# Seven more identity products on TensorE in an attention and feed-forward kernel: two in the gap before attention, five in the last stretch

## The chip, the cores and the metric

The kernel runs on one core of a Trainium2 chip. The metric is device time in microseconds (us) for one execution of the whole program, from first to last. Time before: 474.38 us, the median of three runs (474.07 to 474.48).

## What is computed

The input `x` has 8 sequences of 128 tokens with 256 features. The reference adds two blocks to it, one after the other:

```python
x = x + attn_ref(cond_ref(x, ...), ...)    # a projection with an adapter, then a gated recurrence over 32 heads,
                                           # layer norm, output projection
x = x + ffn_ref(cond2_ref(x, ...), ...)    # windowed attention with a paged cache, then two quantised linear layers
```

Only the second block matters here. Per sequence, attention takes the softmax of the scores over 256 keys, weights the values and projects with `Wo`. The feed-forward part quantises its input per row to 8 bits, multiplies with `w1` quantised to -1, 0 and 1, takes the exact gelu, quantises again and multiplies with `w2`:

```python
h = _bitlinear(x, w1)                      # 256 -> 1024
h = jax.nn.gelu(h, approximate=False)
out = _bitlinear(h, w2)                    # 1024 -> 256
```

## The kernel before, in words

The program is written engine by engine. Every engine has its own list of instructions in an order that is fixed by hand, and semaphores (`wait_ge`, `then_inc`) tie them together. TensorE (PE) multiplies, VectorE (DVE) and ScalarE (ACT) read its results from the eight PSUM banks, GpSimd (POOL) gathers cache rows, and SyncE (SP) issues the plain transfers.

The first and longest part (up to about 335 us) is the recurrence. Then comes the output projection with the keys, values and queries of the second block. Between this and attention lies **the gap** (about 368 to 377 us): DVE and ACT normalise the queries of sequences 4 to 7, DVE makes eight masks, and the rows of keys and values come back from a scratch tensor by gather. PE has no work of the computation there. It runs products that nothing reads, with the helper `awake`: the identity matrix is the stationary operand and columns of the constant tensor `con` are the moving one, in f32. The profile shows each such f32 product as two passes, that is two records of MATMUL.

```python
def awake(cols, at=0):                                   # L1695
    nc.tensor.matmul(bank[:, at, 0:cols], ident, con[:, 0:cols], start=True, stop=True)   # L1697
awake(512)                                               # L1699
for m in range(QL, B):                                   # four products, each behind a mean square
    pe.wait_ge(s_qmsq, m - QL + 1); awake(512)
for n in (1, 3, 5, 7):                                   # four products, each behind a mask
    pe.wait_ge(s_mask, n); awake(256)
awake(256)
```

After it, `keys(0)` transposes the first keys (L1719), and one loop over the eight sequences n runs scores, softmax, the transposes of the probabilities (L1771), the weighted values (L1833), the output of attention (L1779) and, one to three sequences behind, the feed-forward steps.

**The last stretch** begins when the loop is over. PE's order is then: `attention_out(7)`, `ffn_output(5)` (L1851, 8 products), `ffn_input(7)` (L1755, two f16 transposes of the quantised input, waits for `s_xq` from DVE L1333), `hidden(7)` (L1790, four products of 512 columns into banks 5 and 6, waits for ACT L869), `rounded(6)` (L1802, eight f16 transposes of quantised gelu values), `ffn_output(6)`, first half (L1851, 4 products, waits for ACT L855), `rounded_half(7, 0)` and `(7, 1)` (L1812, four transposes each, wait for the halves that DVE L1413 rounds), `ffn_output(6)`, second half (4 products), and `ffn_output(7)` (8 products, wait for ACT L893 and, from the fifth on, for DVE L1465). ACT takes the gelu of sequence 7 in two halves (L884), then L855 and L893. DVE takes the maxima of the halves (L1404), makes the scale (L1407 to L1384), rounds (L1413) and ends with `finished(6)` and `finished(7)` (L1436), which add the residual. Each finished sequence is written out by a transfer that SP issues (L431). Bank 3 is free in this stretch: scores stood there until DVE had read those of sequence 7, and `ffn_output(7)` writes it last.

Of the kernel before, what the change touches and what calls it, by code (L numbers as in the profile page):

```python
# [95 lines left out]
def build(nc, d, out):  # L96
    ctx = ExitStack()
    with ctx:
# [228 lines left out]
        def low_half(words, c):  # L327

            return words.bitcast(F16).rearrange("p (n u) -> p n u", u=2)[:, c * P:(c + 1) * P, 0]
# [29 lines left out]
        def output_bank(m):  # L359

            return bank[:, 7, 2 * T:4 * T] if m < B - 3 else bank[:, m - B + 4, 0:DM]
# [1108 lines left out]
        def _(pe):  # L1470
# [224 lines left out]
            def awake(cols, at=0):  # L1695

                nc.tensor.matmul(bank[:, at, 0:cols], ident, con[:, 0:cols], start=True, stop=True)  # L1697

            awake(512)  # L1699
            for m in range(QL, B):  # L1700
                pe.wait_ge(s_qmsq, m - QL + 1)
                awake(512)
# [48 lines left out]
            def ffn_input(m):  # L1751

                pe.wait_ge(s_xq, m + 1)
                for k in range(KD):
                    last = nc.tensor.transpose(bank[:, 7, k * 64:(k + 1) * 64].bitcast(F16), low_half(xq[m % 4], k), ident16[:])  # L1755
                last.then_inc(s_xt, 1)
# [18 lines left out]
            def attention_out(m):  # L1775

                pe.wait_ge(s_o, m + 1)
                for e in range(2):
                    last = nc.tensor.matmul(bank[:, 7, 0:DM], oT[:, m % 2, e, :], woT[:, e, :], start=e == 0, stop=e == 1)  # L1779
                last.then_inc(s_ao, 1)  # L1780

            def hidden(m):

                pe.wait_ge(s_xte, m + 1)
                pe.wait_ge(s_pte, 4 * min(m + 2, B))
                if m == B - 1:
                    pe.wait_ge(s_gelu, m)
                for c in range(2):
                    for k in range(KD):
                        last = nc.tensor.matmul(bank[:, 5 + c, :], xqT[:, m % 2, k, :], w1q[:, k, c * 512:(c + 1) * 512],  # L1790
                                                start=k == 0, stop=k == KD - 1)
                    if c or m == B - 1:
                        last.then_inc(s_h, 1)

            def rounded(m):

                pe.wait_ge(s_gq, m + 1)
                pe.wait_ge(s_kte, min(m + 4, B))
                if m:
                    pe.wait_ge(s_gte, m)  # L1800
                for c in range(FFT):
                    last = nc.tensor.transpose(bank[:, 0, :][:, c * 64:(c + 1) * 64].bitcast(F16),  # L1802
                                               low_half(gq[m % 2], c), ident16[:])
                last.then_inc(s_gt, 1)

            def rounded_half(m, half):

                pe.wait_ge(s_gq, m + 1 + half)
                pe.wait_ge(s_max, 8 * B)
                pe.wait_ge(s_gte, m)  # L1810
                for c in range(FFT // 2):
                    last = nc.tensor.transpose(bank[:, 4 - 4 * half, c * 64:(c + 1) * 64].bitcast(F16),  # L1812
                                               low_half(gq[m % 2], half * FFT // 2 + c), ident16[:])
                last.then_inc(s_gt, 1)
# [24 lines left out]
            def ffn_output(m, c0=0, c1=FFT):  # L1839

                pe.wait_ge(s_gte, m + 1)
                if m < B - 3:
                    pe.wait_ge(s_o, m + 3)
                    if m:
                        pe.wait_ge(s_fin, m)
                else:
                    pe.wait_ge(s_max, 8 * B)
                for c in range(c0, c1):
                    if m == B - 1 and c == FFT // 2:
                        pe.wait_ge(s_gtl, 1)  # L1850
                    last = nc.tensor.matmul(output_bank(m), gqT[:, m % 2, c * P:(c + 1) * P], w2q[:, c, :],  # L1851
                                            start=c == 0, stop=c == FFT - 1)
                if c1 == FFT:
                    last.then_inc(s_f, 1)
# [23 lines left out]
                    weighted(n)  # L1878
            attention_out(B - 1)
            ffn_output(B - 3)  # L1880
            ffn_input(B - 1)
            hidden(B - 1)
            rounded(B - 2)
            ffn_output(B - 2, 0, FFT // 2)
            rounded_half(B - 1, 0)
            rounded_half(B - 1, 1)
# [70 lines left out]
```

## Time and profile before

| what | value |
| --- | --- |
| median of the runs | 474.38 us (474.07 to 474.48) |
| the profiled execution's own time | 474.1 us |
| its span, first to last instruction | 472.2 us |
| mean granted TensorE clock | 0.993 |
| busy: PE, DVE, ACT, POOL | 445.4, 346.0, 240.9, 137.3 us |

The span is 1.9 us shorter than the time of the same execution. A granted clock of 1.00 is 2.4 GHz, and 0.50 is 1.2 GHz. All times inside the execution are counted from the start of its span. In a timeline, PE's records run on until a product has left the array, so two records in a row overlap by a little. PE's rate is read from the starts, not from the lengths.

### The profile page before, as it was taken

To read this page: it belongs to the slowest core of one execution; us is meant where nothing else is said; L and a number is where in the kernel's file an instruction comes from. 1 tells how busy PE (TensorE), PEld (TensorE's weight loads), DVE (VectorE), ACT (ScalarE), POOL (GpSimd) and SP (SyncE) were. 2 spreads that over 40 slices of the span, in tenths; PEclk is the share of its full clock that TensorE was granted. 3 is DMA by queue.
4 is the path that set the end of the run, shared out by engine and by line. 5 is a ranking of instruction groups with operands and counts; after the bars stand their busy time and mean duration, and the time that the engine had idled before them with its cause. 6 is when DMAs were issued, how large, how long until landed. Compare 5 with 4: busy or idle time off the path is not lost.

```text
span 472.2 us, 9219 instructions
## 1 busy us (share of the span) xinstructions
PE 445.4 (94%) x3293; PEld 354.2 (75%) x3300; DVE 346.0 (73%) x722; ACT 240.9 (51%) x450; POOL 137.3 (29%) x150
## 2 busy tenths in 40 slices
PE   6999999999999999999999999989999997888775
PEld 2578878888888888788788788878888555665453
DVE  1488794985976877958948947954565778899875
ACT  1363554454444634635544535323145478999963
POOL 1776522512403303303304100726331485000000
PEclk9999999999999999999999999999999999999997
DMA  6657224424424522532422100811100111000001
GB/s 227 252 128 239 93 96 89 103 75 89 125 75 77 123 89 50 128 98 79 130 80 59 42 1 1 311 47 47 56 12 12 48 38 54 2 17 21 13 11 35
DMA packets 27050, 38.63 MB, mean 82 GB/s; under 512 B 3013, under 2 KB 22985, under 8 KB 26640
## 3 DMA queue, kind: packets, MB, share of 16 engines
q1 hardware_dynamic: 25616, 35.98, 25.8%
q0 software_dynamic: 1408, 2.33, 1.8%
q8 instruction: 14, 0.23, 0.2%
q14 instruction: 12, 0.10, 0.1%
HBM read 36.96 MB, written 2.23 MB: 83 GB/s over the span
## 4 chain that ended last, share of the span: by engine, by line
PE 80%; ACT 11%; DVE 4%; issue 3%; DMA 1%; POOL 0%; SPq 0%; DVEq 0%; ACTq 0%
PE bank L1613 9%; PE bank L1533 7%; PE bank L1513 7%; PE bank L1580 7%; PE bank L1515 6%; PE bank L1516 6%; PE bank L1547 4%; ACT nwt L834 3%; PE bank L1561 3%; PE bank L1560 3%; PE bank L1559 3%; PE bank L1549 3%; PE bank L1548 3%; PE bank L1571 3%; PE bank L1771 2%
## 5 line engine op out<-in xcount | busy, mean ns | idle before, releaser
L993 DVE TENSOR_TENSOR_SCAN dec<-dec,con 128x1024 f32<-128x1024 f32 x32 | 76.0, 2378 | 0.6 <-DMA dec<-dec_scratch 0.6
L665 ACT COPY bcT<-bank 128x512 f32<-128x512 f32 x64 | 37.5, 586 | 48.8 <-PE bank L1516 48.7
L1613 PE MATMUL bank<-woutT,y_T 128*128 128x257 f32 x256 | 58.0, 380 | 0.0
L702 ACT ACTIVATE sz<-bank 128x512 f32<-128x512 f32 x32 | 19.1, 598 | 72.7 <-PE bank L1549 69.2
L1019 DVE TENSOR_TENSOR gT<-bank,dec 128x512 f32<-128x512 f32 x64 | 40.8, 679 | 20.6 <-PE bank L1533 20.4
L1613 PEld LDWEIGHTS bank<-woutT,y_T 128*128 128x128 f32 x256 | 47.9, 190 | 6.4
L1513 PE MATMUL bank<-h0hi,wbc_hi 128*128 128x512 f32 x128 | 52.5, 410 | 0.0
L1515 PE MATMUL bank<-h0lo,wbc_hi 128*128 128x512 f32 x128 | 50.0, 391 | 0.0
L1516 PE MATMUL bank<-h0hi,wbc_lo 128*128 128x512 f32 x128 | 50.0, 390 | 0.0
L1031 DVE TENSOR_TENSOR ysum<-bank,xd 128x512 f32<-128x512 f32 x32 | 22.1, 689 | 31.9 <-PE bank L1580 22.5
L557 POOL TENSOR_SCALAR woutT<-woutT,gam 128x256 f32<-128x256 f32 x16 | 14.8, 926 | 102.9 <-PE bank L1580 102.9
L1533 PE MATMUL bank<-bcT 64*128 64x128 f32 x512 | 37.2, 285 | 0.0
L1561 PE MATMUL bank<-wxz_hi,h0lo 128*128 128x256 f32 x128 | 36.2, 283 | 0.0
L1560 PE MATMUL bank<-wxz_lo,h0hi 128*128 128x256 f32 x128 | 36.2, 283 | 0.0
L1559 PE MATMUL bank<-wxz_hi,h0hi 128*128 128x256 f32 x128 | 36.1, 282 | 0.0
L1533 PEld LDWEIGHTS bank<-bcT 64*128 64x128 f32 x512 | 31.1, 187 | 6.6 <-issue 5.6
L1580 PE MATMUL bank<-gT,x_sb 128*64 128x128 f32 x512 | 35.0, 279 | 0.1
L1580 PEld LDWEIGHTS bank<-gT,x_sb 128*64 128x64 f32 x512 | 27.3, 136 | 5.5 <-issue 5.0
L1513 PEld LDWEIGHTS bank<-h0hi,wbc_hi 128*128 128x128 f32 x128 | 24.0, 187 | 9.5 <-ACT bcT L665 2.7
L1034 DVE TENSOR_TENSOR y_T<-ysum,sz 128x512 f32 (+1 forms) x32 | 24.8, 776 | 6.5 <-DVE ysum L1031 5.7
L1547 PE MATMUL bank<-h0hi,wxz_hi 128*128 128x512 f32 x64 | 28.4, 444 | 0.0
L707 ACT COPY x_sb<-bank 128x512 f32<-128x512 f32 x32 | 18.7, 585 | 18.5 <-PE bank L1561 18.5
(268 smaller groups left out, 978.6 us busy)
## 6 DMA issues: line engine op xcount, KB each, us to landing
dec<-dec_scratch SPq DMA_DIRECT2D x32, 512.0 KB, 5.1
wbc<-in_wbc SPq DMA_DIRECT2D x8, 512.0 KB, 6.2
wxz<-in_wxz SPq DMA_DIRECT2D x8, 512.0 KB, 3.5
woutT<-in_woutT SPq DMA_DIRECT2D x1, 2080.0 KB, 11.5
nwt<-in_w SPq DMA_DIRECT2D x2, 1024.0 KB, 8.7
x<-in_x SPq DMA_DIRECT2D x2, 512.0 KB, 4.8
newkv_scratch<-kvrow SPq DMA_DIRECT2D x8, 128.0 KB, 1.7
out_x<-y_T SPq DMA_DIRECT2D x8, 128.0 KB, 1.7
```

The source lines that it names most:

```text
L993: nc.vector.tensor_tensor_scan(of, of, eye, 0.0, ALU.mult, ALU.add).then_inc(s_scan, 1)
L1019: nc.vector.tensor_tensor(gT[:, s, k, :, :].rearrange("s (i e) t -> s e i t", e=2), bank[:, 2 + 2 * s:4 + 2 * s, k * PT:(k + 1) * PT].rear ...
L1513: nc.tensor.matmul(bank[:, u % 2, :], wbc_hi[:, k, ms], h0hi[:, k, sl], start=k == 0, stop=False)
L1515: nc.tensor.matmul(bank[:, u % 2, :], wbc_hi[:, k, ms], h0lo[:, k, sl], start=False, stop=False)
L1516: last = nc.tensor.matmul(bank[:, u % 2, :], wbc_lo[:, k, ms], h0hi[:, k, sl], start=False, stop=k == KD - 1)
L1533: last = nc.tensor.matmul(bank[:, 2 + 2 * s + e, b * PT + i * T:b * PT + (i + 1) * T], bcT[rows, i, ts], bcT[rows, 2 + i, ts], start=True, ...
L1547: nc.tensor.matmul(bank[:, 1, :], wxz_hi[:, k, zs], h0hi[:, k, sl], start=k == 0, stop=False)
L1559: nc.tensor.matmul(to, h0hi[:, k, ts], wxz_hi[:, k, 0:GW], start=k == 0, stop=False)
L1560: nc.tensor.matmul(to, h0hi[:, k, ts], wxz_lo[:, k, 0:GW], start=False, stop=False)
L1561: last = nc.tensor.matmul(to, h0lo[:, k, ts], wxz_hi[:, k, 0:GW], start=False, stop=k == KD - 1)
L1580: last = nc.tensor.matmul(bank[e * HP:(e + 1) * HP, 6, i * PT + b * T:i * PT + (b + 1) * T], x_sb[:, s, b * GW + h * HP:b * GW + (h + 1) * ...
L1613: last = nc.tensor.matmul(bank[:, 4 + n % 2, 0:DM + 1], y_T[:, c, n * T:(n + 1) * T], woutT[:, c, 0:DM + 1], start=c == 0, stop=c == FT - 1)
```

## The change

The gap gets three identity products of 512 columns at its beginning in place of one. The last stretch gets three such products into bank 3 between `ffn_output(5)` and `ffn_input(7)`, and two between `rounded(6)` and the first half of `ffn_output(6)`. None of the five has a wait. No other engine's list changes.

```diff
-            awake(512)
+            for m in range(3):
+                awake(512)
             for m in range(QL, B):
                 pe.wait_ge(s_qmsq, m - QL + 1)
                 awake(512)
@@
             attention_out(B - 1)
             ffn_output(B - 3)
+            for m in range(3):
+                awake(512, 3)
             ffn_input(B - 1)
             hidden(B - 1)
             rounded(B - 2)
+            awake(512, 3)
+            awake(512, 3)
             ffn_output(B - 2, 0, FFT // 2)
             rounded_half(B - 1, 0)
             rounded_half(B - 1, 1)
```

## Rows read from the trace of the kernel before

**Rows 1.** The page, busy time by engine and slices of the span.
```profile
PE 445.4 (94%) x3293; PEld 354.2 (75%) x3300; DVE 346.0 (73%) x722; ACT 240.9 (51%) x450; POOL 137.3 (29%) x150
PE   6999999999999999999999999989999997888775
PEclk9999999999999999999999999999999999999997
```

**Rows 2.** Windows of the last stretch: bounds and length, busy time by engine, clock, DMA.
```profile
440.00:459.00 19.00, 15.21 (x152) 10.70 (x152) 15.04 (x52) 15.95 (x28) 0.00 (x0) 1.00 0.05 15
459.10:460.90 1.80, 0.00 (x0) 0.00 (x0) 1.70 (x7) 0.00 (x0) 0.00 (x0) 1.00 0.00 0
460.90:461.80 0.90, 0.32 (x3) 0.15 (x4) 0.83 (x4) 0.47 (x1) 0.00 (x0) 1.00 0.00 0
461.80:462.30 0.50, 0.50 (x3) 0.26 (x4) 0.50 (x2) 0.00 (x0) 0.00 (x0) 1.00 0.00 0
462.40:462.50 0.10, 0.10 (x2) 0.05 (x1) 0.00 (x0) 0.03 (x1) 0.00 (x0) 0.50 0.00 0
469.20:469.30 0.10, 0.10 (x2) 0.00 (x0) 0.00 (x0) 0.00 (x0) 0.00 (x0) 0.90 0.22 72
```

**Rows 3.** Timeline of the last stretch: start, length, engine, line, what, idle before.
```profile
457.99 1.04 PE L1851 MATMUL bank<-sqs,y_T 128*128 128x256 bf16 x8
460.38 0.48 DVE L1333 TENSOR_SCALAR y_T<-bank,qscale 128x256 f32<-128x256 f32 x1
460.92 0.29 PE L1755 MATMUL bank<-ident,y_T 128*128 128x128 f16 x2 [1.89 <-DVE y_T L1333]
461.24 0.47 ACT L869 ACTIVATE y_T<-bank,magic 128x256 bf16<-128x256 f16 x1 [2.93 <-PE bank L1755]
461.77 1.31 PE L1790 MATMUL bank<-w1q,y_T 128*128 128x512 bf16 x4 [0.57 <-ACT y_T L869]
462.47 1.34 ACT L884 ACTIVATE y_T<-bank,back 128x512 f32<-128x512 f32 x2 [0.76 <-PE bank L1790]
462.88 1.06 PE L1802 MATMUL bank<-ident,y_T 128*128 128x128 f16 x8
463.97 1.11 ACT L855 ACTIVATE y_T<-bank,magic 128x1024 bf16<-128x1024 f16 x1 [0.17 <-PE bank L1802]
465.14 1.03 PE L1851 MATMUL bank<-sqs,y_T 128*128 128x256 bf16 x4 [1.21 <-ACT y_T L855]
465.20 0.88 DVE L1413 TENSOR_SCALAR y_T<-y_T,qscale 128x512 f32<-128x512 f32 x2
465.97 1.06 PE L1812 MATMUL bank<-ident,y_T 128*128 128x128 f16 x8
466.64 0.69 ACT L893 ACTIVATE y_T<-bank,magic 128x512 bf16<-128x512 f16 x1 [1.55 <-PE bank L1812]
466.82 2.65 PE L1851 MATMUL bank<-sqs,y_T 128*128 128x256 bf16 x12
467.07 0.42 DVE L1465 TENSOR_SCALAR y_T<-bank 128x512 bf16<-128x512 f16 x1 [0.98 <-PE bank L1812]
469.51 0.48 DVE L1436 SCALAR_TENSOR_TENSOR y_T<-bank,back,x 128x256 f32<-128x256 f32 x1 [1.10 <-PE bank L1851]
```

**Rows 4.** Timeline of the gap, whole and in narrow windows.
```profile
368.48 1.02 PE L1697 MATMUL bank<-con 128*128 128x512 f32 x2
...
370.47 0.70 PE L1697 MATMUL bank<-con 128*128 128x512 f32 x1 [0.97 <-DVE msq L1188]
371.00 0.59 PE L1697 MATMUL bank<-con 128*128 128x512 f32 x1
371.43 1.02 PE L1697 MATMUL bank<-con 128*128 128x512 f32 x2
...
372.29 4.65 PE L1697 MATMUL bank<-con 128*128 128x512 f32 x14
373.84 2.18 DVE L1338 TENSOR_SCALAR y_T<-con,thr 128x256 bf16<-128x256 f32 x8
375.82 1.12 PE L1697 MATMUL bank<-con 128*128 128x256 f32 x4
376.81 0.30 PE L1719 MATMUL bank<-con,kv_old 128*128 128x128 f32 x1
```

**Rows 5.** The gap as one window, columns as in rows 2.
```profile
368.40:376.80 8.40, 7.43 (x23) 3.21 (x22) 7.00 (x29) 3.38 (x10) 3.38 (x4) 1.00 0.17 52
```

## Prediction

> **What bounds the kernel now.** I read the page first: PE is busy for 94% of the span, and the granted clock is at 9 tenths or more in 39 of 40 slices [rows 1]. The mean of 0.993 over 472.2 us is a loss of 0.007 x 472.2 = 3.3 us of clock, so about 6.6 us at half, all of it at the end. The windows of the last stretch place it. Up to 459 us the clock is 1.00. Then PE does nothing from 459.1 to 460.9 and little until 461.8; the clock is 1.00 still until 462.3, and at 462.4 it stands at 0.50. It comes back at 469.2, when the last product has all but left [rows 2]. So the 6.8 us in which the kernel ends run at 1.2 GHz, and both places of waiting that the diff fills lie around them.
>
> The timeline of this stretch shows who ends it [rows 3]. Three lists take turns: DVE rounds the input (460.38), PE transposes it (460.92), ACT copies it (461.24), PE makes the hidden rows (461.77), ACT takes the gelu (462.47), DVE makes the scale and rounds (465.20 to 466.08), PE transposes (465.97), ACT copies (466.64), and PE makes the last 12 products (466.82), after which DVE adds the last residual at 469.51. The steps of DVE and ACT do not depend on PE's clock. PE's do: four products of 256 columns take 1.03 us at half clock, eight took 1.04 at full. With 0.19 us for the last one's way out of the array, a pass of 256 columns takes (1.03 - 0.19) / 4 = 0.21 us at half and (1.04 - 0.19) / 8 = 0.107 at full.
>
> **The price of one identity product.** In the gap, passes of 512 columns start at 371.00 and 371.43, 0.43 us apart [rows 4]. The product has two passes, so 0.86 at full clock. One that PE begins after a wait takes 0.10 more (370.47 to 371.00 is 0.53). At half clock I take twice 0.86, 1.71.
>
> **The gap.** Before, PE starts the first product at 368.48 and then waits 0.97 us for DVE's mean square (370.47). With two more it streams from 368.48 to 368.48 + 6 x 0.427 = 371.04. The product behind the first mean square follows at once, 0.57 late. The four behind mean squares then run in a row to 371.04 + 4 x 0.853 = 374.46, where before they had waited at two places (14 records from 372.29 on stand in 4.65 us). DVE makes eight masks from 373.84 on in 2.18 us, and PE waits for every second, 0.54 apart. Three products of 0.427 bring PE to 375.74. The fourth waits for the seventh mask and started at 375.82 before [rows 4]. So 1.71 us of products fit into 1.79 us of waits and `keys(0)` stays at 376.81. Cost: 0. It is a near thing, 0.08 us, and `keys(0)` stands at the head of the chain to the end. If each of four waits still cost its 0.10, it would be up to 0.3 late; if no wait took anything in, the bound is 1.71. Below nothing: the clock is 1.00 here already [rows 5], so nothing is to be gained in this trace. I take 0, because passes whose wait has been met follow at 0.43 without a break (371.43).
>
> **The three products.** They follow `ffn_output(5)`, whose 8 passes start at 457.99 and leave PE free at 457.99 + 8 x 0.107 = 458.85. Three products: 6 x 0.427 = 2.56, so PE is free at 461.41. `ffn_input(7)` could have started at 460.92 [rows 3]. The three thus overshoot the wait of 1.89 us and cost **+0.50** on the chain (0.35 if the stream is a little tighter; 0.8 if each product took its 0.10 more). Behind them in PE's list are all later steps. Then, at full clock all along:
> - transposes 461.42, ACT L869 461.74 (0.32 later, as before), hidden rows 462.27.
> - gelu 0.70 after it, 462.97 to 464.31 (before 462.47 to 463.81). DVE follows with the same distances: rounded halves ready at about 466.16 and 466.58 (before 465.68 and 466.08).
> - hidden rows take 4 x 0.213 = 0.85 by columns, the eight transposes of `rounded(6)` 8 x 0.055 = 0.44: PE free at 463.56. ACT L855 no longer waits for PE but for the end of the gelu: 464.33 to 465.44, 0.36 later than before.
>
> **The two products.** 463.56 + 1.71 = 465.27. The next step waits for ACT L855 until 465.49. They are hidden, with 0.2 us to spare: cost 0 at full clock, up to 0.1 if they are not so tight.
>
> **The end.** The first half of `ffn_output(6)` takes 4 x 0.107 = 0.43 from 465.49 (before 0.86). PE then waits for DVE: `rounded_half(7, 0)` at 466.20. It was at 465.97 before, but ACT L893 came 0.67 after it. At full clock four transposes take 0.22 + 0.19, so L893 starts at 466.62, as before (466.64), and ends at 467.31. `rounded_half(7, 1)` starts at 466.62, DVE L1465 at 467.04 (467.07 before). The overshoot is now made up. The second half of `ffn_output(6)` runs from 466.86 to 467.29, not to 466.82 + 4 x 0.21 = 467.68. `ffn_output(7)` waits for ACT and starts at 467.36; 8 x 0.107 = 0.86 and 0.19 to leave: DVE adds the residual at **468.42** and not at 469.51. DVE is free then, as `finished(6)` ends at about 467.98, and the write of 2.2 us behind it stays as it is.
>
> The sum: gap 0, three products +0.50, two products 0, shorter passes -1.59, together **-1.09 us**. Against the profiled execution's own time that is 474.1 - 1.1 = 473.0; that time is 0.3 under the median of the runs, so the runs should say 474.38 - 1.09 = **473.3**. By the bounds above (overshoot 0.35 to 0.8, gap 0 to 0.3) the gain lies between 0.5 and 1.25: 473.1 to 473.9.
>
> **The rivals.**
> - *The clock falls a little later.* The products bridge the point at 462.4, but PE still waits 0.3 us before `rounded_half(7, 0)`, has only short passes there, and the clock falls at about 465.8. Then the four transposes take 0.43 each, L893 starts at 466.83 and ends at 467.52, the second half of `ffn_output(6)` ends at 467.9, eight products of 0.213 end at 469.6, and with 0.1 to leave DVE starts at 469.7: +0.2, so 474.6. Against it: with 1.71 us of products between 463.6 and 465.3, PE is busier than it was in the full-clock stretch from 440 to 459, where it was busy for 15.21 of 19 us and waited up to 1.8 us at a time.
> - *The clock falls where it did, and the products run at half.* This is the slower side. It decides by whether the clock at 462.4 is 0.50. The three products were at full speed, so hidden rows still start at 462.27, but then PE has 1.71 + 0.85 + 3.41 (the two products) before `ffn_output(6)`: 468.24 and not 465.14. If the clock comes back there, the rest takes 0.43, then 0.41 to L893, its 0.69, 0.05, 0.86 and 0.19: 470.87, which is +1.4, 475.7. If it does not, PE needs 0.85 + 0.85 + 2.56 more: 472.7, +3.2, 477.6. For it: nothing in this stretch shows that identity products hold the clock. Against it: over the gap, where PE does nothing else for 8 us, the clock is full [rows 5], if without such a long wait ahead of it.
> - *The fall is not tied to the program.* In an execution in which it does not come here, the overshoot of 0.5 us would be all that the change does: 474.9. It would also make the times of before scatter by up to the 1.6 us that half clock costs; three runs lie within 0.41. The Trainium skill, "TensorE: Matmul & The Clock Gate", Part 1, says that the point at which the clock changes is free-running and does not start with the kernel, so that it differs from run to run. By that rule this rival would be likelier than I make it. The scatter of the three runs speaks against it, and one trace cannot settle it.
> - *The gap is late.* The 0.08 us to spare is not there and `keys(0)`, with all behind it, moves by 0.3 to 1.7: 473.6 to 475.0.
>
> **How the numbers follow.** The forecast has 0.64, the later fall 0.12, the fall in place 0.08, the untied fall 0.08, the late gap 0.08. A measurement of this kernel tells 0.2%, 0.95 us, from no change, so "faster" is below 473.4. The forecast lies at 473.3, hard by this bound; as the gain is more likely under- than overcounted in the transposes and products, whose way out I kept at the same 0.19, I give it 0.48 of its 0.64 as faster and 0.16 as same. The later and the untied fall (0.20) are same. The fall in place is 0.07 slower and 0.01 same, the late gap 0.05 same and 0.03 slower. Faster 0.48, same 0.42, slower 0.10. The range takes in the forecast's own, the later fall and most of the untied one: 472.7 to 474.8; beyond it lies the fall in place.
>
> **What would show it.** In the profile after: the clock at 1.00 in every window from 459 to 469; `ffn_input(7)` at about 461.4 with no wait before it; L855 held by the gelu; no wait of ACT L893 beyond 466.64; the last 12 products in some 1.6 us and not 2.65; the last residual at 468.4; `keys(0)` at 376.8. I am wrong if a 0.50 stands anywhere before 468, if `keys(0)` is late, or if the overshoot is not made up by the two steps of half the length before L893 and L1465.

## The result: 0.15% faster, and the profile after

The changed kernel takes 473.62 us, median of 15 runs (472.86 to 474.33). The kernel before takes 474.55 (473.02 to 475.06), also over 15 runs, among them the three that the prediction had. The ratio is 0.9985, 95% interval [0.9978, 0.9992]: a gain of 0.7 us by the ratio and by the means (474.34 and 473.61), and of 0.9 by the medians. That is clear of zero, but under the 0.2% that was called a difference, so "faster", to which the prediction gave 0.48, did not come, and "same", 0.42, did. The time of 473.3 that was forecast is 0.3 too low. Half of this, 0.17, is the level of the kernel before (474.55 and not 474.38); the other half, 0.16, is the gain (0.93 by the medians and not 1.09).

The page of the changed kernel has the clock at 9 tenths or more in the last slice too, where it was 7 before [rows 1]:

```profile
PE 449.0 (95%) x3307; PEld 355.6 (75%) x3314; DVE 344.9 (73%) x722; ACT 241.0 (51%) x450; POOL 135.5 (29%) x150
PEclk9999999999999999999999999999999999999999
```

Its windows of the last stretch (columns as in [rows 2]: length, busy PE, PEld, DVE, ACT, POOL, clock, DMA):

```profile
459.10:460.90 1.80, 1.80 (x11) 1.15 (x9) 1.64 (x3) 0.09 (x1) 0.00 (x0) 1.00 0.00 0
462.40:462.50 0.10, 0.10 (x3) 0.01 (x1) 0.10 (x1) 0.00 (x0) 0.00 (x0) 1.00 0.00 0
465.00:466.00 1.00, 1.00 (x4) 0.34 (x2) 0.97 (x3) 1.00 (x2) 0.00 (x0) 1.00 0.02 2
```

PE was idle from 459.1 to 460.9 before and is busy throughout now. A clock of 0.50 stands nowhere in this execution, whose mean is 1.000. The timeline of the changed kernel answers to [rows 3]. Its lines behind the gap are numbered one higher, L1852 for L1851.

```profile
458.86 1.04 PE L1852 MATMUL bank<-sqs,y_T 128*128 128x256 bf16 x8
459.73 2.74 PE L1697 MATMUL bank<-con 128*128 128x512 f32 x6
461.25 0.48 DVE L1333 TENSOR_SCALAR y_T<-bank,qscale 128x256 f32<-128x256 f32 x1
462.31 0.28 PE L1756 MATMUL bank<-ident,y_T 128*128 128x128 f16 x2
463.15 1.04 PE L1791 MATMUL bank<-w1q,y_T 128*128 128x512 bf16 x4 [0.57 <-ACT y_T L869]
463.85 1.27 ACT L884 ACTIVATE y_T<-bank,back 128x512 f32<-128x512 f32 x2 [0.76 <-PE bank L1791]
464.47 1.94 PE L1697 MATMUL bank<-con 128*128 128x512 f32 x4
465.01 1.11 ACT L855 ACTIVATE y_T<-bank,magic 128x1024 bf16<-128x1024 f16 x1
466.24 0.60 PE L1852 MATMUL bank<-sqs,y_T 128*128 128x256 bf16 x4
467.07 0.80 PE L1813 MATMUL bank<-ident,y_T 128*128 128x128 f16 x8 [0.23 <-DVE y_T L1413]
467.50 0.69 ACT L893 ACTIVATE y_T<-bank,magic 128x512 bf16<-128x512 f16 x1 [1.38 <-PE bank L1813]
467.70 1.59 PE L1852 MATMUL bank<-sqs,y_T 128*128 128x256 bf16 x12
469.33 0.48 DVE L1436 SCALAR_TENSOR_TENSOR y_T<-bank,back,x 128x256 f32<-128x256 f32 x1 [0.51 <-PE bank L1852]
```

This execution reaches the last stretch 0.87 us later than that of the trace before (458.86 against 457.99), so the spans, 472.0 and 472.2, hide what the change does. From here on I measure inside an execution. The **tail length** is the time from the first product of `ffn_output(5)` to the start of the last residual: 469.51 - 457.99 = 11.52 before, 469.33 - 458.86 = **10.47** after, a gain of 1.05. The 0.87 are older than the change's places. The first product of the gap already starts 0.83 later (369.31 against 368.48), and from `keys(0)` to `ffn_output(5)` every trace of this document takes 81.2 us, and from the start of the last residual to the end of the span 2.7. The difference arises in the first 13 us, where PE begins with passes of 512 columns. Before:

```profile
8.01 3.80 PE L1485 MATMUL bank<-y_T 128*128 128x512 f32 x8
11.65 1.88 PE L1490 MATMUL bank<-y_T 128*128 128x512 f32 x4
```

After:

```profile
8.08 4.61 PE L1485 MATMUL bank<-y_T 128*128 128x512 f32 x8
12.53 1.88 PE L1490 MATMUL bank<-y_T 128*128 128x512 f32 x4
```

The same eight passes take 3.80 us in the one execution and 4.61 in the other. Their starts tell why: the first passes begin 0.85 us apart, the rate of half clock, and later ones 0.43 apart. In the trace before, the change of rate comes behind the pass of 8.01, in that of the changed kernel only behind that of 9.79. (This is read from the rate; the clock column has 1.00 there.) Over fourteen traces the eight passes take 3.60 to 4.86 us, and the first product of the gap starts anywhere from 368.1 to 369.8, in kernels that do not differ before it; the longer the one, the later, in the main, the other. A tail length leaves this scatter out, and so says more here than a single span does. But it is not all of an execution's time, which matters in experiment 7.

### The profile page after: what moved, and what is told of

Same layout as the page of the kernel before. It is cut to its first block, busy times and chain, and to the rows that moved or that the text cites. A ratio compares the mean times of both kernels' runs of the same rounds, so it can differ in the third digit from the quotient of the medians.

```text
span 472.0 us, 9247 instructions
## 1 busy us (share of the span) xinstructions
PE 449.0 (95%) x3307; PEld 355.6 (75%) x3314; DVE 344.9 (73%) x722; ACT 241.0 (51%) x450; POOL 135.5 (29%) x150
## 4 chain that ended last, share of the span: by engine, by line
PE 81%; ACT 10%; DVE 4%; issue 3%; DMA 1%; SPq 0%; DVEq 0%; ACTq 0%
PE bank L1613 9%; PE bank L1533 7%; PE bank L1513 7%; PE bank L1580 7%; PE bank L1515 6%; PE bank L1516 6%; PE bank L1547 4%; ACT nwt L834 3%; PE bank L1561 3%; PE bank L1560 3%; PE bank L1559 3%; PE bank L1549 3%; PE bank L1548 3%; PE bank L1571 3%; PE bank L1697 2%
```

## The experiments

All experiments keep the rest of the kernel as it is. Besides the tail length I read the **gap length**, from the first product of the gap to `keys(0)`: 376.81 - 368.48 = 8.33 before [rows 4], 377.60 - 369.31 = 8.29 after. Of every run there is also the mean clock of its execution, so that kinds of executions can be counted without a trace.

### 1. The last stretch alone

```diff
-            for m in range(3):
-                awake(512)
+            awake(512)
             for m in range(QL, B):
```

> The gap has its one product again, the last stretch keeps its five. I call tail length the time from the first product of ffn_output(5) to the start of the last residual: 11.52 us before, 10.47 in the changed kernel. My theory: the whole gain is in the tail, by the clock. Then the tail length is 10.47 within 0.1, the clock 1.00 throughout, and the time is that of the changed kernel, 0.7 to 1.1 us under before. Rival: the two products in the gap give something too (a fall there in some executions, or an earlier keys(0)); then this kernel is measurably slower than the changed one.

Tail length 469.38 - 458.91 = 10.47, gap length 8.30. The tail is the changed kernel's to 0.01. The time is less clear. The median is 473.82 over 12 runs against 474.30 over 35 runs of before, 0.5 us less and not the 0.7 to 1.1 expected, and the ratio is 0.9995 [0.9986, 1.0004]. That interval takes in no change as well as part of the changed kernel's, so the time neither shows the gain nor settles whether the gap adds to it. The gap is settled by its length, here and in experiment 2.

### 2. The gap alone

> Only the two more products in the gap. My theory: from the first product of the gap to keys(0) it stays 8.3 us (8.33 before, 8.29 in the changed kernel), tail length 11.5, a clock of 0.50 from about 462 to 469, time as before within 0.3 us. Rival: the gap costs; keys(0) comes 0.1 to 0.3 later after the first product of the gap, or the time is 0.5 us above before. Rival 2: it gains, 0.3 us or more under before.

The edit keeps the two products of the gap and drops the five of the last stretch. Gap length 8.31. Ratio 1.0009 [1.0000, 1.0017], median 474.44. The clock falls as before. The tail length is 469.81 - 458.48 = 11.33, and not 11.52, because the fall comes at another point of the work. Windows of this kernel:

```profile
463.30:463.40 0.10, 0.10 (x6) 0.10 (x3) 0.00 (x0) 0.10 (x1) 0.00 (x0) 1.00 0.00 0
463.40:463.50 0.10, 0.10 (x5) 0.10 (x3) 0.00 (x0) 0.10 (x1) 0.00 (x0) 0.64 0.00 0
470.00:470.20 0.20, 0.00 (x0) 0.00 (x0) 0.20 (x1) 0.00 (x0) 0.00 (x0) 0.50 0.00 0
```

It falls at about 463.4, 4.9 us behind the start of `ffn_output(5)`, and is at half still at 470; in the first trace it fell at 462.4, 4.4 behind. The products in the gap cost nothing and bring nothing that this trace shows. One thing is left open: of the 12 executions none has a mean clock of 0.996, against 10 of the 35 of before, and these are its quick ones (experiment 7). Twelve are too few to tell this from chance.

### 3. Two products in the first place, not three

```diff
-            for m in range(3):
+            for m in range(2):
                 awake(512, 3)
             ffn_input(B - 1)
```

> Two products, not three, ahead of ffn_input(7). My theory: the third is the overshoot of 0.5 us. Two end at 458.85 + 1.71 = 460.6 on the clock of the trace before, ahead of the rounded input at 460.87, so ffn_input(7) starts 2.93 after ffn_output(5) and not 3.45, the clock stays at 1.00, and the tail length is 9.95; the time 1.3 to 1.6 us under before. Rival: two do not keep the clock; it falls to 0.50 near 462, the two products of the second place run at half, and the tail length is 11.5 or more.

```profile
459.06 1.04 PE L1852 MATMUL bank<-sqs,y_T 128*128 128x256 bf16 x8
459.93 1.88 PE L1697 MATMUL bank<-con 128*128 128x512 f32 x4
461.99 0.29 PE L1756 MATMUL bank<-ident,y_T 128*128 128x128 f16 x2 [0.18 <-DVE y_T L1333]
469.02 0.48 DVE L1436 SCALAR_TENSOR_TENSOR y_T<-bank,back,x 128x256 f32<-128x256 f32 x1 [0.51 <-PE bank L1852]
```

In this timeline PE waits 0.18 us for DVE again, `ffn_input(7)` starts 2.93 behind `ffn_output(5)` (3.45 in the changed kernel), and the tail length is **9.96**. The third product is the overshoot, 0.51 us, and two keep the clock as well: 11 of 12 executions have a mean of 1.00, one 0.999. Ratio 0.9985 [0.9975, 0.9994], median 473.41, which is 0.9 under before and not the 1.3 to 1.6 expected. The time cannot tell this kernel from the changed one, the tail length can.

### 4. The first place alone

```diff
             rounded(B - 2)
-            awake(512, 3)
-            awake(512, 3)
             ffn_output(B - 2, 0, FFT // 2)
```

> The three products stay, the two of the second place go. Theory A: both places are needed; the clock is 1.00 past 462.4 but falls to 0.50 before the last products, tail length 11.3 to 11.7, no gain left. Theory B: the second place does nothing; tail length 10.4, the clock 1.00 up to the last product, the time as the changed kernel.

The profiled execution says theory B:

```profile
458.24 1.04 PE L1852 MATMUL bank<-sqs,y_T 128*128 128x256 bf16 x8
468.72 0.48 DVE L1436 SCALAR_TENSOR_TENSOR y_T<-bank,back,x 128x256 f32<-128x256 f32 x1 [0.51 <-PE bank L1852]
```

The tail length is 468.72 - 458.24 = 10.48, the clock 1.00. `ffn_output(6)` starts 465.56 - 458.24 = 7.32 behind `ffn_output(5)`, against 466.24 - 458.86 = 7.38 with the two products, so these cost 0.06 off the chain. The other executions say something else: seven of ten took 473.4 (473.15 to 473.67) with a mean clock of 1.00, three took 475.32 to 475.62 with 0.996. The ratio over both kinds is 1.0005 [0.9989, 1.0022]. The same kernel was run again.

> The kernel with the three products alone once more; three of its ten executions had a mean clock of 0.996 and took 475.5 us, seven had 1.00 and took 473.4. Theory A: the fall comes in the wait of PE between rounded(6) and ffn_output(6), depending on where the chip's decision lies against the work; if the profiled execution is one of these, 0.50 stands from about 465 to 469, the tail length is 12.2 to 12.6. Theory B: the slow ones lose their time ahead of the last stretch; tail length 10.5 in any profile.

The profiled execution had full clock again (tail length 10.48), six of ten had 0.995 or 0.996 and took 474.99 to 475.56, four had 1.00 and took 472.56 to 473.56. Two further executions were traced, to catch one of the others:

> The three products alone, one more look. In 9 of 20 executions so far the mean clock was 0.995 or 0.996 and the time 475.0 to 475.6; the two profiles fell into the others (tail length 10.48). If this profile shows a clock of 0.996: theory, 0.50 stands from the wait between rounded(6) and ffn_output(6) on, all 20 short steps behind it at half, tail length 12.2 to 12.6. Otherwise 10.48 again, which settles nothing.

> The three products alone, same kernel as the look before it: at a mean clock of 0.996 a tail length of 12.2 to 12.6 with 0.50 up to its end, at 1.00 a tail length of 10.48.

Both had full clock, 473.39 and 473.32 us, tail lengths 10.47 and 10.48. So 9 of 22 executions lose about 2 us, and where the clock stands at 0.50 in them no trace shows. What is shown is that they come with the lower mean clock, and that they are gone with the two products in place: 27 of 27 executions of the changed kernel (15 and 12) have a mean of 1.00, and none of the 12 of experiment 1, whose last stretch is the same, is under 0.999. Not all of the 2 us need lie in the tail. The four traces of this kernel all have an early gap (first product at 368.3 to 368.8); in other kernels it began as late as 369.8. That 1 us of the 2 is such a late start is my estimate, which no trace of a dear execution confirms.

### 5. The second place alone

```diff
             ffn_output(B - 3)
-            for m in range(3):
-                awake(512, 3)
             ffn_input(B - 1)
```

> No product ahead of ffn_input(7), the two behind rounded(6) stay. Where the clock falls near 462 to 463.5, as in the kernels without the three products, the two run at half: 3.4 us and not 1.7, and first half of ffn_output(6) starts late. Theory A (products cannot bring the clock back in time): tail length 12.5 to 13.5 against 11.52 before, time 1 to 2 us over before. Theory B (they bring it back before the last products): tail length 10.5 to 11.5, no slower than before.

Theory B holds. The timeline of this kernel, then its windows:

```profile
458.62 1.04 PE L1852 MATMUL bank<-sqs,y_T 128*128 128x256 bf16 x8
463.28 0.89 PE L1803 MATMUL bank<-ident,y_T 128*128 128x128 f16 x8
463.96 3.38 PE L1697 MATMUL bank<-con 128*128 128x512 f32 x4
467.18 0.60 PE L1852 MATMUL bank<-sqs,y_T 128*128 128x256 bf16 x4
468.07 1.77 PE L1852 MATMUL bank<-sqs,y_T 128*128 128x256 bf16 x12
469.87 0.48 DVE L1436 SCALAR_TENSOR_TENSOR y_T<-bank,back,x 128x256 f32<-128x256 f32 x1 [0.68 <-PE bank L1852]
```

```profile
463.50:464.00 0.50, 0.50 (x9) 0.50 (x5) 0.17 (x1) 0.50 (x2) 0.00 (x0) 0.50 0.39 111
466.80:467.00 0.20, 0.20 (x2) 0.00 (x0) 0.00 (x0) 0.00 (x0) 0.00 (x0) 0.82 0.00 0
467.00:469.00 2.00, 1.88 (x19) 1.34 (x18) 0.72 (x2) 0.69 (x1) 0.00 (x0) 1.00 0.00 0
```

The clock falls near 463.4, the two products take 3.4 us at half, and `ffn_output(6)` starts 467.18 - 458.62 = 8.56 behind and not 7.15 as before. But the clock comes back at about 466.9, while the products run, and the last 12 products take 1.77 us and not 2.65. Tail length 469.87 - 458.62 = 11.25, 0.27 under the trace before; ratio 0.9991 [0.9982, 1.0000].

That the products bring the clock back is shown by comparison with experiment 2, which has none in the last stretch: the fall comes at the same point (4.8 and 4.9 behind), but lasts 3.4 us here and beyond 470.0, over 6.5, there. The executions agree: 8 of 11 have a mean of 0.996 and none one of 0.993, which is that of 9 of 12 in experiment 2. Identity products thus bring the clock back even where they run at half, and what they lose by lateness they about regain. They are not the only way back, as the second trace of experiment 7 shows.

### 6. Two and two, one product in the gap, with the changed kernel beside it

```diff
-            for m in range(3):
-                awake(512)
+            awake(512)
@@
             ffn_output(B - 3)
-            for m in range(3):
+            for m in range(2):
                 awake(512, 3)
```

> The gap has one product again, the last stretch two and two. Theory (the gap's products do nothing, the third of the first place costs 0.5): tail length 9.95, the clock 1.00 in every execution up to the last product, time 0.3 to 0.5 us under the changed kernel that runs beside it, and 0.8 to 1.2 under before. Rival: the gap's products matter; then it is not faster than the changed kernel.

> The changed kernel itself, beside the two others on one chip. Theory: tail length 10.47 and the clock 1.00 in every execution. The kernel before has executions with a mean clock of 0.993 (around 474.4 us) and of 0.996 (around 473.3); the changed kernel should lie at 473.6 to 473.7, 0.7 under the first kind and 0.4 over the second, because it pays the overshoot of 0.5 in all of them.

This version has the best median, 472.84 us, ratio **0.9974** [0.9963, 0.9985]; the changed kernel beside it on one chip has 473.48, 0.9985 [0.9975, 0.9995]. Against before the gain is clear. Against the changed kernel the two intervals overlap, and it is the tail lengths that part them, 469.46 - 459.49 = 9.97 and 468.73 - 458.26 = 10.47: of the 0.64 between the medians the third product explains 0.50. Four of the 12 executions have a mean clock of 0.999. In the one of them that was traced nothing of the last stretch is lost, as the clock falls only after the last product. The timeline of this version, then its windows:

```profile
459.49 1.04 PE L1851 MATMUL bank<-sqs,y_T 128*128 128x256 bf16 x8
469.46 0.48 DVE L1436 SCALAR_TENSOR_TENSOR y_T<-bank,back,x 128x256 f32<-128x256 f32 x1 [0.51 <-PE bank L1851]
```

```profile
466.00:469.50 3.50, 3.19 (x26) 1.82 (x24) 2.37 (x9) 0.94 (x2) 0.00 (x0) 1.00 0.00 1
469.50:472.20 2.70, 0.00 (x0) 0.00 (x0) 0.45 (x1) 0.00 (x0) 0.00 (x0) 0.87 0.29 97
```

### 7. The kernel before, traced again

Its 35 runs beside experiments 1 to 4 fall into kinds: 20 with a mean clock of 0.993, median 474.38; 4 with 0.995, 474.39; 10 with 0.996, **473.26**; 1 with 1.00, 473.23. The 35 runs beside experiments 5 and 6 have 23, 4, 6 and 1 of these, and one with 0.994. Only the first of these kinds stands in the rows that the prediction had.

> The kernel before, looked at again. Two kinds of executions: mean clock 0.993 (most, around 474.5 us) and 0.996 (a quarter, around 473.2). Theory: in the second kind the fall comes at the same wait but the clock is back before the last products, so that the tail length is 10.1 to 10.6 and not 11.5. Rival: the fall comes later, and only the last products are at half, tail length 11.2 or more; then something else makes these executions 1.1 us shorter.

> The kernel before, same as the look before it: at a mean clock of 0.996 a tail length of 10.1 to 10.6 with the clock back before the last twelve products, at 0.993 a tail length of 11.3 to 11.6.

The two traces hit two kinds. The first, 0.995, timeline and windows:

```profile
459.09 1.04 PE L1851 MATMUL bank<-sqs,y_T 128*128 128x256 bf16 x8
467.42 2.51 PE L1851 MATMUL bank<-sqs,y_T 128*128 128x256 bf16 x12
469.96 0.48 DVE L1436 SCALAR_TENSOR_TENSOR y_T<-bank,back,x 128x256 f32<-128x256 f32 x1 [1.22 <-PE bank L1851]
```

```profile
464.00:466.00 2.00, 0.45 (x8) 0.28 (x6) 1.60 (x5) 1.84 (x3) 0.00 (x0) 1.00 0.20 66
467.50:468.00 0.50, 0.50 (x6) 0.26 (x4) 0.38 (x1) 0.41 (x1) 0.00 (x0) 0.68 0.00 0
468.00:469.00 1.00, 1.00 (x7) 0.75 (x6) 0.53 (x2) 0.00 (x0) 0.00 (x0) 0.50 0.08 16
```

The wait of 1.9 us passes at full clock, the fall comes at about 467.7, 8.6 behind `ffn_output(5)`, and catches only the last products: tail length 469.96 - 459.09 = 10.87. The second trace, 0.996:

```profile
457.62 1.04 PE L1851 MATMUL bank<-sqs,y_T 128*128 128x256 bf16 x8
460.55 0.29 PE L1755 MATMUL bank<-ident,y_T 128*128 128x128 f16 x2 [1.89 <-DVE y_T L1333]
461.40 1.89 PE L1790 MATMUL bank<-w1q,y_T 128*128 128x512 bf16 x4 [0.57 <-ACT y_T L869]
466.58 1.59 PE L1851 MATMUL bank<-sqs,y_T 128*128 128x256 bf16 x12
468.21 0.48 DVE L1436 SCALAR_TENSOR_TENSOR y_T<-bank,back,x 128x256 f32<-128x256 f32 x1 [0.51 <-PE bank L1851]
```

```profile
461.30:461.40 0.10, 0.00 (x0) 0.00 (x1) 0.10 (x1) 0.05 (x1) 0.00 (x0) 0.84 0.00 0
464.70:464.80 0.10, 0.00 (x0) 0.00 (x0) 0.07 (x2) 0.10 (x1) 0.00 (x0) 0.59 0.00 0
465.00:466.00 1.00, 0.65 (x5) 0.36 (x6) 0.93 (x5) 0.29 (x1) 0.00 (x0) 1.00 0.00 0
```

Here the fall comes earlier, at about 461.4, and stretches the hidden rows (1.89 us for 1.04) and `rounded(6)`. The clock is back at 464.8, ahead of all that follows, and with no identity product running. The tail length is 468.21 - 457.62 = 10.59. The theory of the expectation holds for this trace; the first trace is a third kind that neither side had named.

| kernel before, trace | fall, us behind `ffn_output(5)` | tail length | first product of the gap | span |
| --- | --- | --- | --- | --- |
| second trace, mean clock 0.996 | 3.7, back at 7.2 | 10.59 | 368.07 | 470.9 |
| rows of the prediction, 0.993 | 4.4 | 11.52 | 368.48 | 472.2 |
| first trace, 0.995 | 8.6 | 10.87 | 369.56 | 472.7 |
| (gap alone, same last stretch, 0.993) | 4.9 | 11.33 | 368.96 | 472.5 |

The two last columns say what the tail length alone does not. The first trace has a tail shorter by 0.65 than the rows of the prediction and yet a longer span, because its gap begins 1.08 later. The second is 1.3 shorter, 0.93 by its tail and 0.41 by its start. So the kinds differ in how long the first passes of the kernel run slow as well as in where the fall comes.

## Why the prediction was right, and where its size was off

- **The overshoot of the three products, +0.50.** `ffn_input(7)` starts 3.45 behind `ffn_output(5)` and not 2.93: +0.52. Experiment 3 takes the third away and gets 0.51 back. Right.
- **The gap, 0.** Gap lengths in fourteen traces with one or three products lie at 8.29 to 8.36, but for one of 8.48, with one product. Right, and the 0.08 us to spare sufficed.
- **The two products, hidden with 0.2 to spare.** Hidden, but not with room. ACT L855 starts 6.15 behind `ffn_output(5)`, 0.19 earlier than I worked out: at full clock both halves of the gelu take 1.27 us and not 1.34, and L855 begins 0.1 before their record ends (465.01 against 465.12). The products end level with it: `ffn_output(6)` starts 0.06 later than without them. It has 0.2 us until DVE's rounded halves, so this costs nothing.
- **The end.** L893 starts 8.64 behind (before 8.65), L1465 9.04 (before 9.08), so the overshoot is made up as worked out; the last 12 products take 1.59 us, where I had some 1.6; the last residual comes 10.47 behind, where the sum has 468.42 - 457.99 = 10.43. The gain was to be 1.09 and is 1.05, against the trace that the sum was made on.
- **The step that missed its size: carrying 1.09 from that execution over to the median of all.** The prediction subtracted the whole of it from 474.38 and gave the rival in which the fall is not tied to the program 0.08, as three runs within 0.41 us spoke against it. That rival named the right fact: the fall comes 3.7, 4.4, 4.9 and 8.6 us behind the same instruction in four traces. The Trainium skill, "TensorE: Matmul & The Clock Gate", Part 1, says that the point at which the clock changes is free-running and varies from run to run, and these traces agree. Its time, 474.9, did not come: the changed kernel takes 473.6, and the one execution in 35 of before with a mean clock of 1.00 took 473.2 and not 474.4. The changed kernel has a tail of 10.47 in both its traces, which is 1.05, 0.40 or 0.12 less than in the three traces of before, and 0.86 less than in the gap-only kernel. The kind that the prediction's trace shows is the commonest and has the longest tail. An estimate from these tails, weighted by how often the kinds came (20, 4 and 10), is (20 x 1.05 + 4 x 0.40 + 10 x 0.12) / 34 = 0.70 us, where the means differ by 0.72. It rests on one trace of each kind. The median, which mostly falls in the commonest kind, shows 0.9. Three runs were too few: 10 of 35 are of the 0.996 kind, so three runs show none of them in about (25/35)^3 = 36% of cases.
- **The later fall, as a rival of the changed kernel.** In 27 executions of it none has a mean clock under 1.00, so the wait before `rounded_half(7, 0)`, 0.23 us, brought a fall in none of them. Without the two products 9 of 22 executions lose clock: the second place does its work in executions of which there is no trace.
- **The fall in place, the slower side.** It came in none of the 27 executions either. Its one visible part, products at half clock, is in experiment 5: 3.4 us as worked out. Its price there was lower than I had it for two reasons: the fall came behind the hidden rows (463.4, they began at 462.41), which I had at half too, and the clock was back within the products and not behind them.

What stays open: where the 0.50 stands in the 9 executions of experiment 4, and how much of their 2 us lies in the tail; and why the two-and-two kernels with one and with three products in the gap, alike in tail length (9.97 and 9.96) and gap length to 0.2, have medians of 472.84 and 473.41. They ran on different chips, and the scatter of the first 13 us, 1.7 us over fourteen traces, is larger than this difference.

## What to carry to other kernels

Products that keep TensorE's clock up should end before the wait that they fill does: here the third one gave back 0.51 of the 1.55 us that full clock is worth in this stretch (11.52 to 9.97). Where the clock falls in one trace, take the mean clocks of many executions before taking its cost as that of the median, since another execution may meet the fall at another instruction and pay anything from 0.6 to 1.55 us for it (tail lengths 10.59 to 11.52 against 9.97, one trace of each kind). A piece that changes nothing in the profiled execution, like the two later products, may still be what removes the dear executions; counting them shows it.

## What the runs showed of the hardware

The same program meets the fall at points that are 5 us apart (3.7 and 8.6 us behind the same instruction), and in one execution the clock was back at 464.8, after a fall at about 461.4, in the middle of a wait of TensorE. The clock can come back while nothing but identity products runs (about 466.9 in experiment 5), and it can fall in the midst of dense products (467.7 in the first trace of experiment 7, 0.3 us after the last 12 had begun). TensorE does not need to be idle throughout for a fall: in the rows of the prediction its longest wait ahead of it was 1.89 us. The first passes of the kernel run at the rate of half clock, 0.85 us apart, and how long they do so differs between executions: the same eight passes took 3.60 us in one and 4.86 in another, and the gap then began at 368.1 and at 369.8.
